# A two-pass attention over 12,544 keys: half of the maxima taken by copying scores to SBUF and folding them there

## The chip, the cores and the metric

One core of a Trainium2 chip runs the whole program, twelve layers in one launch. The metric is the device time of one execution in microseconds. Engines are named as in the profile: PE (TensorE), PEld (its weight loads), DVE (VectorE), ACT (ScalarE), POOL (GpSimd), SP (SyncE, which here only issues DMAs).

## The reference, cut to what matters

The model has four groups of a cross-attention, a self-attention and a feed-forward part. The change touches only two of the four cross-attentions, l0x and l3x. Both let 128 query rows look at 12,544 context rows with 16 heads of width 16:

```
q = x @ Wq + bq                      # 128 x 256, 16 heads of 16
k = ctx @ Wk + bk ; v = ctx @ Wv + bv  # 12544 x 256 each
s = q_h . k_h / 4                    # per head: 128 x 12544
o = softmax(s) @ v_h                 # per head: 128 x 16
x = x + concat(o) @ Wo + bo
```

l0x also bounds its scores and treats non-finite values apart, for which it needs the largest absolute value of the context (`absmax`, then `cabs`).

## The kernel before, in words

Both layers are written by the same five functions, `x16_sp`, `x16_act`, `x16_pe`, `x16_dve`, `x16_pool`, one per engine. Each engine runs its own list in order, and semaphores tie the lists together. The order is written out by hand.

**Pass one** makes keys and values and takes a bound of the scores for each query and head. It goes over 14 blocks of 896 context rows. For block b:

- SP loads two pieces of the transposed context (`load`, L320 and L321) into `d1`, `d2`, and stores finished keys and values to HBM (`store`, L327 and L329).
- ACT rounds the block to float16 (`split`, L369 and L370), POOL forms the rests (`low`, L649 and L650).
- PE makes eight *pieces*: four of keys (5 products of 448 columns each) and four of values (10, 10, 10 and 5 products of 256 columns), recorded at L205, into PSUM banks 4 to 7.
- ACT takes them out (`k_out` L376, `v_out` L382), DVE makes the low part of the keys (`k_low`, L565).
- PE then multiplies the float16 keys with `Qm`, a matrix of queries in which the rows of all other heads are zero, once for each head and each half of 448 keys: 32 products of 448 columns a block (L456), in 16 *sets* of two banks. Sets alternate between banks 0, 1 and banks 2, 3.
- DVE reduces each set to two columns of maxima (`reduce`, L556: 896 values per row from PSUM). PE may write set j only after the reduce of set j - 2.

Pieces of block b + 1 stand between the sets of block b: after every second set one piece. In l0x DVE also takes the absolute maxima of each context block (`take_abs`, L571, two reduces of 896 values from SBUF), with SP waiting for them before it reloads the buffer.

After the last block DVE gathers the maxima (L592), and builds with them rows that subtract the bound in pass two (L597 to L601).

**Pass two** goes over the keys twice, for eight heads each time, in 98 tiles of 128 keys: PE `scores` (L493), ACT `probs`, the exponential of 1024 values per row (L411), in l0x DVE `clamp` (L610), PE `gather` (L502). Probabilities lie in a ring `P16` of PR = 7 tiles. SP loads keys and values back, seven tiles at a time, into a ring of four.

Of the kernel before, what the change touches and what calls it, by code (L numbers as in the profile page):

```python
# [116 lines left out]
def program(nc, d, upto, known, found):  # L117
    ctx = ExitStack()
    with ctx:
# [120 lines left out]
        set_done, set_max, abs_done = sem("max_set_scores"), sem("max_set_taken"), sem("absmax_taken")  # L240
        s16_done, p16_done, clamp_done, u16_done = (sem("scores16"), sem("probs16"), sem("probs16_bounded"),
# [21 lines left out]
        maxes = area(24128, 2 * BLOCKS, 16)  # L263
        absmax = area(24576, 2, BLOCKS)
        att16, att16T, mean_o, U16T = area(21440, 256), area(21696, 256), area(21952, 256), area(22208, 512)
        PR = 7
        P16 = area(3072, PR, 1024)
        diag16 = [area(3072 + 1024 * i, 2048, dt=F16) for i in range(2)]
# [9 lines left out]
        flag = sb("flag", [128, 4])  # L278
        LOW, HIGH = 80.0, 60.0
# [31 lines left out]
        def x16_sp(l):  # L311
# [31 lines left out]
            for s in range(2 * BLOCKS):  # L343
# [14 lines left out]
                sp.dma_start(VS[:, r, :], Vd[b, half, :, :]).then_inc(kv_in[r], 16)  # L358

        def x16_act(S, l):  # L360
# [24 lines left out]
            def pieces(b, u, ahead=None):  # L385
                for p in range(4):
                    k_out(b, u, p)
                if ahead is not None:
                    split(ahead, 1 - u)
                for p in range(4, 8):  # L390
                    v_out(b, u, p)
# [3 lines left out]
            pieces(0, 0)  # L395
            with act.Fori(0, BLOCKS // 2 - 1) as k:
                for u in range(2):
                    pieces(k * 2 + (1 + u), 1 - u, k * 2 + (2 + u))
            pieces(BLOCKS - 1, 1)
# [4 lines left out]
            for half in range(2):  # L404
# [8 lines left out]
                tile_slots(act, TILES, 4 * PR, (probs, 0))  # L413

        def x16_pe(S, l):
# [65 lines left out]
            for half in range(2):  # L481
                base = t0 + half * TILES

                def scores(t, k):
                    s, n = half * BLOCKS + k // PR, slice(k % PR * 128, k % PR * 128 + 128)
                    u = (s + 1) % KEYS_RING
                    if k % PR == 0:
# [9 lines left out]
                def gather(t, k):  # L497
                    pe.wait_ge(clamp_done if i == 0 else p16_done, t + (1 + (half * TILES if i == 0 else base)))
                    for j in range(8):
                        c = 32 * (j % 4)  # L500
                        a = k % PR * 136 + j * 17
                        last = nc.tensor.matmul(ps[c:c + 17, 4 + half, j // 4 * 128:j // 4 * 128 + 128],  # L502
                                                VS[:, (half * BLOCKS + k // PR) % KEYS_RING, a:a + 17], P16[:, k % PR, j * 128:j * 128 + 128],
# [4 lines left out]
                tile_slots(pe, TILES, 4 * PR, (scores, 2), (gather, 0))  # L508
# [15 lines left out]
        def x16_dve(S, l):  # L524
# [29 lines left out]
            def reduce(b, j):  # L554
                dve.wait_ge(set_done, b * 16 + (j + 1 + 16 * b0))
                nc.vector.tensor_reduce(maxes[:, bass.ds(b * 2 + j // 8, 1), 2 * (j % 8):2 * (j % 8) + 2  # L556
                                              ].rearrange("p o h -> p (o h)"),
                                        ps[:, j % 2 * 2:j % 2 * 2 + 2, 0:448], AX, ALU.max).then_inc(set_max, 1)
# [9 lines left out]
            def take_abs(b, u):  # L568
                dve.wait_ge(block_in[u], (b - u) * 16 + 32)
# [1930 lines left out]
```

## Time and profile before

| | |
|---|---|
| median of 3 runs | 3432.78 us (3426.76 to 3443.47) |
| profiled execution | 3422.89 us, span 3421.1 us |
| PE busy | 2656.2 us, 78% |
| DVE busy | 1852.0 us, 54% |
| ACT busy | 1476.0 us, 43% |
| POOL busy | 482.9 us, 14% |
| mean granted clock of PE | 0.873 |
| l0x pass one, first reduce to last | 50 to 331 us |
| l0x pass two | 343 to 563 us |
| l3x pass one, first reduce to last | 2668 to 2927 us |
| l3x pass two | 2938 to 3158 us |

Busy shares are means over twelve unlike layers. What a change in one layer is worth is read from a stretch of that layer: the timeline there, and which engine is never idle in it. A duration in the timeline runs to the last result; the next instruction of the same engine may start a little before that, so the spacing of starts is what an instruction costs an engine that is always busy.

### The profile page before, as it was taken

The page shows a single profiled execution, that of the slowest core. Times are in us where ns is not written, and L with a number is a line of the kernel's source. Part 1 is how long each engine was busy: PE and PEld are TensorE (multiplying, and loading weights), DVE is VectorE, ACT ScalarE, POOL GpSimd, SP SyncE. Part 2 cuts the span into 40 slices and gives each one's busy share as a digit, 9 for nine tenths or more (in the row PEclk, how much of TensorE's full clock was granted, in tenths as well). Part 3 has the DMA queues.
Part 4 walks back from the last instruction along what each step waited for, and adds up shares of the span by engine and source line. Part 5 has one row for each costly group of instructions (what it writes and reads, how often), then busy time and mean ns, then how long its engine had stood idle before and what let it go on. Part 6 is the DMA issues. An engine that isn't in the chain of part 4 may idle for free.

```text
span 3421.1 us, 57369 instructions
## 1 busy us (share of the span) xinstructions
PE 2656.2 (78%) x21228; PEld 1612.0 (47%) x21228; DVE 1852.0 (54%) x2369; ACT 1476.0 (43%) x1954; POOL 482.9 (14%) x346
## 2 busy tenths in 40 slices
PE   5777998557768950288799999999983888899546
PEld 3332555541226630133377776777763344455324
DVE  7999664447763446599832322222225899200453
ACT  2222985018876600011166666666630333698000
POOL 1110000000000005200033333333310221000000
PEclk8998998565589965599999999999985999899778
DMA  3445774244200024311122222222202444775232
GB/s 139 132 132 156 143 148 101 92 165 121 81 4 0 0 85 126 102 37 44 40 73 69 73 70 69 70 72 70 73 22 98 132 150 135 162 149 109 77 86 88
DMA packets 199502, 316.13 MB, mean 92 GB/s; under 512 B 49412, under 2 KB 146904, under 8 KB 198120
## 3 DMA queue, kind: packets, MB, share of 16 engines
q1 hardware_dynamic: 194280, 297.91, 31.6%
q0 software_dynamic: 5120, 16.78, 1.7%
q8 instruction: 73, 1.20, 0.2%
q14 instruction: 29, 0.24, 0.0%
HBM read 261.51 MB, written 53.12 MB: 92 GB/s over the span
## 4 chain that ended last, share of the span: by engine, by line
PE 56%; DVE 25%; issue 9%; ACT 4%; DMA 2%; POOL 2%; DVEq 1%; SPq 0%; ACTq 0%; POOLq 0%
PE ps L205 25%; PE ps L830 11%; DVE big L556 7%; PE ps L502 6%; PE ps L493 6%; DVE newmax L907 4%; PE ps L456 2%; DVE big L565 1%; PE ps L1443 1%; POOL big L1834 1%; PE ps L194 1%; ACT big L1317 1%; PE ps L1115 1%; DMA big<-in_ctxT 1%; PE ps L2080 1%
## 5 line engine op out<-in xcount | busy, mean ns | idle before, releaser
L205 PE MATMUL ps<-big 128*128 128x512 f16 (+8 forms) x3708 | 753.5, 351 | 61.6 <-POOL big L650 42.0
L929 DVE TENSOR_TENSOR big<-big 128x1024 f16<-128x1024 f32 x196 | 240.2, 1226 | 587.6 <-ACT big L749 587.6
L205 PEld LDWEIGHTS ps<-big 128*128 128x128 f16 (+3 forms) x3708 | 381.1, 111 | 339.1 <-issue 53.0
L556 DVE TENSOR_REDUCE big<-ps 128x896 f32 (+1 forms) x448 | 462.0, 1083 | 14.0 <-PE ps L456 11.7
L830 PE MATMUL ps<-big 128*128 128x193 f16 x4704 | 424.4, 246 | 0.0
L830 PEld LDWEIGHTS ps<-big 128*128 128x128 f16 x4704 | 398.1, 97 | 46.8 <-DVE big L929 0.5
L411 ACT ACTIVATE big<-ps 128x1024 f32<-128x1024 f32 x392 | 400.4, 1024 | 37.9 <-PE ps L493 8.9
L953 POOL TENSOR_TENSOR big<-big 128x578 f16<-128x578 f32 x196 | 289.4, 1478 | 806.8 <-ACT big L755 806.8
L456 PE MATMUL ps<-big 128*128 128x448 f16 x896 | 255.9, 370 | 101.9 <-DVE big L556 96.3
L748 ACT ACTIVATE big<-ps 128x1024 f16<-128x1024 f32 x196 | 200.6, 1023 | 305.8 <-PE ps L205 305.8
L205 PE MATMUL ps<-big,weights_even 128*128 (+5 forms) x620 | 223.1, 465 | 114.3 <-ACT big L1289 48.8
L502 PE MATMUL ps<-big 128*17 128x128 f32 x6272 | 247.1, 275 | 1.8 <-DVE big L610 1.5
L493 PE MATMUL ps<-big 98*128 98x256 f16 x1568 | 238.5, 275 | 2.7 <-ACT big L411 2.7
L907 DVE TENSOR_REDUCE newmax<-ps 128x4 f32<-128x1792 f32 x112 | 218.8, 2023 | 4.1 <-PE ps L795 4.1
L749 ACT ACTIVATE big<-ps 128x1024 f32<-128x1024 f32 x196 | 200.0, 1021 | 0.0
L205 PEld LDWEIGHTS ps<-big,weights_even 128*128 128x128 bf16 (+3 forms) x620 | 69.7, 116 | 273.8 <-issue 200.8
L794 PE MATMUL ps<-big 128*128 128x448 f16 x448 | 161.0, 359 | 33.5 <-DVE newmax L907 27.4
L610 DVE TENSOR_SCALAR big<-big 128x1024 f32<-128x1024 f32 x196 | 136.1, 694 | 89.4 <-ACT big L411 89.4
L456 PEld LDWEIGHTS ps<-big 128*128 128x128 f16 x896 | 58.9, 98 | 260.0 <-DVE big L556 241.3
L502 PEld LDWEIGHTS ps<-big 128*17 128x17 f32 x6272 | 137.7, 96 | 84.5 <-issue 74.7
L493 PEld LDWEIGHTS ps<-big 98*128 98x128 f16 x1568 | 121.8, 97 | 95.3 <-issue 81.8
L795 PE MATMUL ps<-big 65*128 65x448 f16 x448 | 160.0, 357 | 0.0
(389 smaller groups left out, 2744.7 us busy)
## 6 DMA issues: line engine op xcount, KB each, us to landing
big<-in_ctx_tiles SPq DMA_DIRECT2D x196, 289.0 KB, 2.8
big<-keys_split SPq DMA_DIRECT2D x336, 112.0 KB
values<-big SPq DMA_DIRECT2D x28, 952.0 KB, 6.8
big<-values SPq DMA_DIRECT2D x56, 476.0 KB
keys_split<-big SPq DMA_DIRECT2D x56, 448.0 KB, 3.4
big<-in_ctxT SPq DMA_DIRECT2D x84, 224.0 KB
big<-in_l0f_w SPq DMA_DIRECT2D x16, 1024.0 KB, 7.7
big<-in_ctxT SPq DMA_DIRECT2D x28, 448.0 KB, 7.1
```

Source lines behind the costliest of these rows:

```text
L205: last = nc.tensor.matmul(out, a, b, start=(i == 0), stop=(i == len(pairs) - 1))
L411: nc.scalar.activation(P16[:, k % PR, :], psf[:, k % 2 * 1024:k % 2 * 1024 + 1024], ACT.Exp).then_inc(p16_done, 1)
L456: last = nc.tensor.matmul(ps[:, j % 2 * 2 + h % 2, 0:448], Qm[:, h * 128:h * 128 + 128], kh[:, u, h // 8, j // 8 * 448:j // 8 * 448 + 448] ...
L493: last = nc.tensor.matmul(ps[:, k % 2 * 2 + k4 // 2, k4 % 2 * 256:k4 % 2 * 256 + 256], KS[0:98, u, k4, n], Qst[0:98, a:a + 256], start=Tru ...
L502: last = nc.tensor.matmul(ps[c:c + 17, 4 + half, j // 4 * 128:j // 4 * 128 + 128], VS[:, (half * BLOCKS + k // PR) % KEYS_RING, a:a + 17], ...
L556: nc.vector.tensor_reduce(maxes[:, bass.ds(b * 2 + j // 8, 1), 2 * (j % 8):2 * (j % 8) + 2].rearrange("p o h -> p (o h)"), ps[:, j % 2 * 2 ...
L748: nc.scalar.activation(Ph[:, u, :], src, ACT.Exp).then_inc(ph_done, 1)
L749: nc.scalar.activation(P[:, u, :], src, ACT.Exp).then_inc(probs_done, 1)
L830: last = nc.tensor.matmul(ps[:, 4 + j // 2, j % 2 * 193:j % 2 * 193 + 193], part[:, u, j * 128:j * 128 + 128], src[:, 384:577], start=Fals ...
L907: nc.vector.tensor_reduce(newmax[:, u, 4 * g:4 * g + 4], ps[:, 4 * (g % 2):4 * (g % 2) + 4, 0:CHUNK], AX, ALU.max).then_inc(max_red_done, 1)
L929: nc.vector.tensor_tensor(Pl[:, u, :], P[:, u, :], Ph[:, u, :], ALU.subtract).then_inc(lo_done, 1)
L953: nc.gpsimd.tensor_tensor(parts[:, r, 1, :], packed[:, r, :], parts[:, r, 0, :], ALU.subtract).then_inc(tile_lo, 1)
```

## The change

Of the 16 sets of a block, DVE still reduces the even ones from PSUM (banks 0, 1). The odd ones (banks 2, 3) are now copied by ACT to SBUF as float16, scaled by 1/16 (`copy`), and DVE *folds* each copy into a running elementwise maximum `most` (`fold`), which is reduced once at the end of the pass. The sets' products read only the 64 rows that hold a head, so that the two products of a set use different halves of the array's rows. A block's loads are asked for ahead of the stores. The absolute maxima of l0x move to pass two: the context is loaded again into `dabs`, half a block at a time, and reduced between the clamps. `P16` shrinks to four tiles to make room. The layers' other work is the same.

```diff
+        copies, most = area(21440, 2, BK, dt=F16), area(22336, 8, 448, dt=F16)
-        PR = 7
+        PR = 4
+        dabs = area(7168, 2, BK)
...
                 if not first:
                     sp.wait_ge(split_ready["lo"], b + (b0 - 1))
-                    if i == 0:
-                        sp.wait_ge(abs_done, b * 2 - 2)
...
                 for u in range(2):
+                    load(k * 2 + (2 + u), u, False)
                     store(k * 2 + u, u)
-                    load(k * 2 + (2 + u), u, False)
...
+                if i == 0:
+                    if s >= 2:
+                        sp.wait_ge(abs_done, s - 1)
+                    sp.dma_start(dabs[:, s % 2, :], d["ctxT1" if half == 0 else "ctxR"][:, b * BK:b * BK + BK]
+                                 ).then_inc(abs_in[s % 2], 16)
...
+            def copy(b, q):
+                o = b * 8 + (q + 8 * b0)
+                act.wait_ge(set_done, b * 16 + (2 * q + 2 + 16 * b0))
+                if not isinstance(b, int) or b or q >= 2:
+                    act.wait_ge(set_folded, o - 1)
+                nc.scalar.activation(heads(copies[:, q % 2, :], 2), ps[:, 2:4, 0:448], ACT.Copy, scale=1.0 / 16
+                                     ).then_inc(set_copied, 1)
+
+            def block(b, u, more, ahead=None):
+                for q in range(8):
+                    copy(b, q)
+                    if more:
+                        (k_out if q < 4 else v_out)(b + 1, 1 - u, q)
+                    if q == 3 and ahead is not None:
+                        split(ahead, u)
...
-                    pe.wait_ge(set_max, b * 16 + (j - 1 + 16 * b0))
+                    pe.wait_ge(set_copied if j % 2 else set_max, b * 8 + (j // 2 + 8 * b0))
                 for h in range(2 * (j % 8), 2 * (j % 8) + 2):
-                    last = nc.tensor.matmul(ps[:, j % 2 * 2 + h % 2, 0:448], Qm[:, h * 128:h * 128 + 128],
-                                            kh[:, u, h // 8, j // 8 * 448:j // 8 * 448 + 448], start=True, stop=True)
+                    r = slice(h % 2 * 64, h % 2 * 64 + 64)
+                    last = nc.tensor.matmul(ps[:, j % 2 * 2 + h % 2, 0:448], Qm[r, h * 128:h * 128 + 128],
+                                            kh[r, u, h // 8, j // 8 * 448:j // 8 * 448 + 448], start=True, stop=True)
...
+            S.link(nc.vector.memset(most[:, :, :], -65504.0))
...
+            def fold(b, q):
+                o = b * 8 + (q + 8 * b0)
+                dve.wait_ge(set_copied, o + 1)
+                if not isinstance(b, int) or b or q >= 4:
+                    dve.wait_ge(set_folded, o - 3)
+                m = most[:, 2 * (q % 4):2 * (q % 4) + 2, :]
+                nc.vector.tensor_tensor(m, m, heads(copies[:, q % 2, :], 2), ALU.max).then_inc(set_folded, 1)
...
+            def block(b, u, more, first=False):
+                for q in range(8):
+                    reduce(b, q)
+                    if q:
+                        fold(b, q - 1)
+                    elif not first:
+                        fold(b - 1, 7)
+                    if more and 2 <= q < 6:
+                        k_low(b + 1, 1 - u, q - 2)
...
+            S.link(nc.vector.tensor_tensor(most[:, :, 0:224], most[:, :, 0:224], most[:, :, 224:448], ALU.max))
+            S.link(nc.vector.tensor_reduce(mhl[:, 0, 0:8], most[:, :, 0:224], AX, ALU.max))
...
+                    def turn(n, tiles):
+                        for k in range(tiles):
+                            clamp(n * TURN + k, k)
+                            if k % PER_BLOCK == 3:
+                                s = k // PER_BLOCK
+                                take_abs(n * KEYS_RING + (s + half * BLOCKS), s % 2)
```

DVE, l0x, the thirteenth block (written out behind the loop). The reduces are `big<-ps 128x2`, `k_low` is `128x448`, the fold `128x896`. Before:

```order
L556 TENSOR_REDUCE big<-ps 128x2 [waits max_set_scores] x4
L565 TENSOR_TENSOR big<-ps,big 128x448 [waits block_kv_stored1,k_hi]
L556 TENSOR_REDUCE big<-ps 128x2 [waits max_set_scores] x2
L565 TENSOR_TENSOR big<-ps,big 128x448 [waits k_hi]
L556 TENSOR_REDUCE big<-ps 128x2 [waits max_set_scores] x2
```

The same engine now, in the first block, third to fifth pair of sets:

```order
L578 TENSOR_REDUCE big<-ps 128x2 [waits max_set_scores]
L588 TENSOR_TENSOR big<-big 128x896 [waits max_set_copied]
L595 TENSOR_TENSOR big<-ps,big 128x448 [waits k_hi]
L578 TENSOR_REDUCE big<-ps 128x2 [waits max_set_scores]
L588 TENSOR_TENSOR big<-big 128x896 [waits max_set_copied]
```

Each second reduce has become a fold, one pair later than its set, and it waits for ACT instead of PE.

ACT, l0x, the last pieces taken out in pass one and what follows. Before:

```order
L376 ACTIVATE big<-ps 128x448 [waits block_kv_stored1,kv_piece]
L376 ACTIVATE big<-ps 128x448 [waits kv_piece] x3
L382 ACTIVATE big<-ps 128x32x16 [waits kv_piece] x3
L382 ACTIVATE big<-ps 128x16x16 [waits kv_piece]
L402 ACTIVATE big<-ps 2x512 [waits pe_steps] x4
```

ACT now, in the first block, around the split of a block ahead (L377, L378):

```order
L398 ACTIVATE big<-ps 128x896 [waits max_set_folded,max_set_scores]
L384 ACTIVATE big<-ps 128x448 [waits kv_piece]
L377 ACTIVATE big,sumc<-big 128x896 [waits kv_piece,ctx_block_loaded0]
L378 ACTIVATE big,sumc<-big 128x896
L398 ACTIVATE big<-ps 128x896 [waits max_set_folded,max_set_scores]
L390 ACTIVATE big<-ps 128x32x16 [waits kv_piece]
```

A copy (L398) now stands ahead of each piece that ACT takes out, and the split stands between two copies.

## Rows read from the trace of the kernel before

**Rows 1.** Page, part 4: the chain that ended last, by line.

```profile
PE ps L205 25%; PE ps L830 11%; DVE big L556 7%; PE ps L502 6%; PE ps L493 6%; DVE newmax L907 4%; PE ps L456 2%; DVE big L565 1%; PE ps L1443 1%; POOL big L1834 1%; PE ps L194 1%; ACT big L1317 1%; PE ps L1115 1%; DMA big<-in_ctxT 1%; PE ps L2080 1%
```

**Rows 2.** Timeline, l0x pass one (start us, us, engine, line, op, what, count, [idle before]).

```profile
206.06 1.26 PE L205 MATMUL ps<-big 128*128 128x256 f16 x10
...
209.06 2.07 DVE L571 TENSOR_REDUCE big<-big 128x896 f32 x2
...
211.04 7.24 DVE L556 TENSOR_REDUCE big<-ps 128x896 f32 x7
...
214.18 0.55 PE L456 MATMUL ps<-big 128*128 128x448 f16 x2 [0.45 <-DVE big L556]
...
214.56 1.11 PE L205 MATMUL ps<-big 128*128 128x448 f16 x5
...
218.21 0.61 DVE L565 TENSOR_TENSOR big<-ps,big 128x448 f16<-128x448 f32 x1
...
218.74 2.08 DVE L556 TENSOR_REDUCE big<-ps 128x896 f32 x2
```

**Rows 3.** Timeline: first reduce and what follows the last, l0x, then l3x.

```profile
50.21 4.08 DVE L556 TENSOR_REDUCE big<-ps 128x896 f32 x4 [3.17 <-PE ps L456]
...
331.05 0.90 DVE L592 TENSOR_REDUCE runmax<-big 128x16 f32<-128x448 f32 x1
...
2668.44 3.09 DVE L556 TENSOR_REDUCE big<-ps 128x896 f32 x3 [3.19 <-PE ps L456]
...
2926.74 0.90 DVE L592 TENSOR_REDUCE runmax<-big 128x16 f32<-128x448 f32 x1
```

**Rows 4.** Groups by form on ScalarE (xcount | busy us, mean ns | idle before).

```profile
L411 ACT ACTIVATE big<-ps 128x1024 f32<-128x1024 f32 x392 | 400.4, 1024 | 37.9 <-PE ps L493 8.9
...
L376 ACT ACTIVATE big<-ps 128x448 f16<-128x448 f32 x112 | 60.8, 543 | 202.4 <-PE ps L205 202.4
...
L369 ACT ACTIVATE big<-big 128x896 f16<-128x896 f32 x28 | 26.6, 949 | 63.7 <-DMA big<-in_ctxR 32.8 <-DVE big L552 30.9
```

**Rows 5.** Groups by form on VectorE, float16 in and out.

```profile
L601 DVE TENSOR_TENSOR big<-ident,mhl 128x2048 f16<-128x2048 f16 x4 | 9.2, 2293 | 0.1
...
L549 DVE TENSOR_SCALAR big<-big,consts 96x1024 f16<-96x1024 f16 x4 | 1.9, 483 | 0.1
```

**Rows 6.** POOL's two lines and VectorE meeting it (min/median/max ns; then timeline).

```profile
L649 POOL TENSOR_TENSOR big<-big x28: 1872/1882/1887, 35.1 to 2884.6; 128x896 f16<-128x896 f32 x28
...
L953 POOL TENSOR_TENSOR big<-big x196: 1203/1497/1757, 1680.2 to 2513.8; 128x578 f16<-128x578 f32 x196
...
2003.26 1.23 DVE L929 TENSOR_TENSOR big<-big 128x1024 f16<-128x1024 f32 x1 [3.00 <-ACT big L749]
...
2004.05 1.50 POOL L953 TENSOR_TENSOR big<-big 128x578 f16<-128x578 f32 x1 [2.66 <-ACT big L755]
```

**Rows 7.** Timeline, l1x: weight loads where 128-row and 64-row products alternate.

```profile
800.04 0.10 PEld L205 LDWEIGHTS ps<-big,weights_even 64*128 64x128 bf16 x1 [0.38 <-issue]
800.53 0.10 PEld L205 LDWEIGHTS ps<-big,weights_even 128*128 128x128 bf16 x1 [0.38 <-issue]
```

**Rows 8.** Timeline, l0x start: the memset of V2.

```profile
26.48 3.23 DVE L551 MEMSET big<- 128x3808 f32 x1 [0.86 <-DVE big L549]
```

**Rows 9.** Timeline, l0x pass two.

```profile
401.74 0.69 DVE L610 TENSOR_SCALAR big<-big 128x1024 f32<-128x1024 f32 x1 [0.41 <-ACT big L411]
402.25 0.61 PE L493 MATMUL ps<-big 98*128 98x256 f16 x4
...
402.79 0.63 PE L502 MATMUL ps<-big 128*17 128x128 f32 x16
```

**Rows 10.** Stretches: us, busy of PE, PEld, DVE, ACT, POOL, granted clock, DMA share, GB/s.

```profile
130.00:132.00 2.00, 1.80 (x8) 1.05 (x9) 1.87 (x3) 0.00 (x0) 0.00 (x0) 0.55 0.00 0
250.00:290.00 40.00, 30.91 (x174) 14.66 (x171) 39.83 (x44) 12.41 (x24) 6.89 (x5) 1.00 0.43 141
...
344.00:450.00 106.00, 105.24 (x1903) 62.95 (x1904) 66.66 (x96) 98.33 (x97) 0.00 (x0) 1.00 0.73 144
```

More of the change, by code:

```diff
@@ L278, in program @@
         flag = sb("flag", [128, 4])
+        TURN = KEYS_RING * PER_BLOCK
         LOW, HIGH = 80.0, 60.0
@@ L383, in v_out @@
                                      heads(ps[:, pieces_bank(p), 0:n * 256], n * 16), ACT.Copy).then_inc(v_done, 1)
[L385 to L391, printed above, removed]
+            def copy(b, q):
[12 more added lines that the diff above has]
+                        split(ahead, u)
             S.eng.wait_ge(*S.at("dve", "ready"))
@@ L394, in x16_act @@
             split(1, 1)
-            pieces(0, 0)
-            with act.Fori(0, BLOCKS // 2 - 1) as k:
+            for q in range(8):
+                (k_out if q < 4 else v_out)(0, 0, q)
+            block(0, 0, True, 2)
+            block(1, 1, True, 3)
+            with act.Fori(1, BLOCKS // 2 - 1) as k:
                 for u in range(2):
-                    pieces(k * 2 + (1 + u), 1 - u, k * 2 + (2 + u))
-            pieces(BLOCKS - 1, 1)
+                    block(k * 2 + u, u, True, k * 2 + (2 + u))
+            block(BLOCKS - 2, 0, True)
+            block(BLOCKS - 1, 1, False)
             for g in range(4):
@@ L507, in x16_pe @@
                                  skip_group_check=True)
-                tile_slots(pe, TILES, 4 * PR, (scores, 2), (gather, 0))
+                tile_slots(pe, TILES, TURN, (scores, 2), (gather, 0))
             S.eng.wait_ge(*S.at("dve", "UT"))
@@ L566, in k_low @@
                                         ALU.subtract).then_inc(kl_done, 1)
-            def take_abs(b, u):
-                dve.wait_ge(block_in[u], (b - u) * 16 + 32)
-                for k, src in enumerate((d1, d2)):
-                    nc.vector.tensor_reduce(absmax[:, k, bass.ds(b, 1)], src[:, u, :], AX, ALU.max,
-                                            apply_absolute_value=True).then_inc(abs_done, 1)
-            def block(b, u, more, ahead=None):
-                for j in range(16):
-                    reduce(b, j)
-                    if more and j in (3, 5, 7, 9):
-                        k_low(b + 1, 1 - u, (j - 3) // 2)
-                    if ahead is not None and i == 0 and j == 12:
-                        take_abs(ahead, u)
@@ L581, in x16_dve @@
-            if i == 0:
-                take_abs(0, 0)
-                take_abs(1, 1)
+            def block(b, u, more, first=False):
+                for q in range(8):
+                    reduce(b, q)
[5 more added lines that the diff above has]
+                        k_low(b + 1, 1 - u, q - 2)
             for p in range(4):
                 k_low(0, 0, p)
-            with dve.Fori(0, BLOCKS // 2 - 1) as k:
+            block(0, 0, True, True)
@@ L587, in x16_dve @@
+            block(1, 1, True)
+            with dve.Fori(1, BLOCKS // 2 - 1) as k:
                 for u in range(2):
-                    block(k * 2 + u, u, True, k * 2 + (2 + u))
+                    block(k * 2 + u, u, True)
             block(BLOCKS - 2, 0, True)
             block(BLOCKS - 1, 1, False)
-            dve.wait_ge(set_max, 16 * (b0 + BLOCKS))
-            S.link(nc.vector.tensor_reduce(runmax[:, :], maxes.rearrange("p c h -> p h c"), AX, ALU.max))
+            fold(BLOCKS - 1, 7)
@@ L611, in clamp, with take_abs @@
                                                 ).then_inc(clamp_done, 1)
-                    tile_slots(dve, TILES, 4 * PR, (clamp, 0))
+                    def take_abs(s, u):
+                        dve.wait_ge(abs_in[u], (s - u) * 8 + 16)
+                        nc.vector.tensor_reduce(absmax[:, bass.ds(s, 1)], dabs[:, u, :], AX, ALU.max,
+                                                apply_absolute_value=True).then_inc(abs_done, 1)
+                    def turn(n, tiles):
[4 more added lines that the diff above has]
+                                take_abs(n * KEYS_RING + (s + half * BLOCKS), s % 2)
+                    with dve.Fori(0, TILES // TURN) as n:
+                        turn(n, TURN)
+                    turn(TILES // TURN, TILES % TURN)
+                dve.wait_ge(abs_done, 2 * BLOCKS)
+                S.link(nc.vector.tensor_reduce(cabs[:, 0:1], absmax, AX, ALU.max))
                 S.link(nc.vector.tensor_reduce(flag[:, 0:2], sumc[:, :, :], AX, ALU.add))
```

32 lines of the change are left out of this document (19 added, 13 removed).

## The prediction

> **What bounds the kernel now.** I read the page's chain by line first: it is spread over twelve layers, but the reduces of pass one (L556, 7%) and the products of pass two (L502 and L493, 6% each) stand in it [rows 1]. Then the stretches, to see which engine is never idle. In pass one of l0x it is DVE, busy 39.83 of 40 us, while ACT is busy 12.41 and PE 30.91, at a granted clock of 1.00 [rows 10]. The timeline there gives what each instruction costs DVE, from start to start [rows 2]: a reduce (218.21 - 211.04)/7 = 1.02 us, two absolute maxima 211.04 - 209.06 = 1.98, a k_low 218.74 - 218.21 = 0.53. A block is then 16 x 1.02 + 4 x 0.53 = 18.4 us, in l0x 1.98 more, 20.4. From the first reduce to L592, 14 blocks of which the last has no k_low, it took 331.05 - 50.21 = 280.8 us in l0x and 2926.74 - 2668.44 = 258.3 in l3x [rows 3], which with 16 x 1.02 = 16.3 for the last leaves 20.3 and 18.6 for each other block. So pass one is DVE's instruction list, and only what shortens that list moves it. Pass two is another case: PE begins one tile's gather 0.54 us after its scores [rows 9] and repeats each 1.1 us, busy 105.24 of 106 us [rows 10].
>
> **The change, pass one, engine by engine.** I number the eight pairs of sets of a block q = 0 to 7.
>
> DVE loses 8 reduces (8.2 us) and, in l0x, the absolute maxima (1.98). It gains 8 folds of 896 float16 values from two SBUF inputs. No row has this operation. Upper end: L601, 2293 ns for 2048 [rows 5], and L929, 1.23 us for 1024 [rows 6], lie on 1.04 ns a value and 0.16 us fixed, which is 1.09 for 896. Lower end: L549, a float16 operation with one tensor input, 483 ns for 1024 [rows 5], is 0.42. I take 0.63, half that slope and the same fixed part: L549 at 16 bits is well under the clamp's 0.69 for 1024 values of 32 bits [rows 9], so width counts on this engine, and L601's inputs are both broadcasts, while the fold's are plain. Since starts overlap by 0.08 (2.08 for two reduces is 1.02 + 1.06), it costs DVE 0.55. DVE's list is 8 x 1.02 + 8 x 0.55 + 4 x 0.53 = 14.7 us, against 18.4 and 20.4.
>
> By the Trainium skill (VectorE: DVE Perf Modes, the perf-mode tier table) tensor_tensor on 16-bit SBUF operands runs at two values a cycle; its formula gives an estimate of 624 ns for 896. The sum is the same by it.
>
> ACT gains 8 copies of 896 values from PSUM: between L376, 543 ns for 448, and L411, 1024 for 1024 [rows 4], 0.92 us. With 8 pieces of about 0.54 and a split of 2 x 0.95 it is busy 7.4 + 4.3 + 1.9 = 13.6 us a block. Under DVE's list, but in order: a split of 1.9 us ahead of copy 4 holds up one set.
>
> PE. A product of 448 columns takes 0.19 us (1.11 for five with a tail of 0.17), one of 256 takes 0.108 (1.26 for ten) [rows 2]. The pieces stay, 20 x 0.19 + 35 x 0.108 = 7.6 us. The 32 products of the sets were 6.1 us. Now two of them use different rows. No row shows two row halves at once; bounds are no overlap (0.38 a set, as 214.18 to 214.56 [rows 2]) and full overlap (0.19). I take 0.24, since the 16 passes of a gather, four column strips, end within 0.63 us with tail [rows 9], 0.03 each for 128 columns where 448 take 0.19, that is 0.054: strips do run together. Against this, changing from 128-row to 64-row products costs: in l1x, where they alternate at half clock, weight loads stand 0.49 us apart [rows 7], 448 columns at 1.2 GHz are 0.37, so 0.12 each time. There are two changes in each q.
>
> The period of a block, q by q. With k_low (q = 2 to 5) DVE is last: 1.02 + 0.55 + 0.53 = 2.10, four times 8.4. In q = 0 and 1 DVE needs 1.57 and PE 0.12 + 0.48 + 0.12 + 0.95 = 1.67, but the next reduce also waits for the loop through one buffer, since DVE now has only banks 0 and 1: reduce 1.08, hand-over, mode change 0.12, set 0.24, tail 0.17, hand-over, together 1.7; two are 3.4. q = 6 has a value piece of 1.08, PE 1.8; q = 7 the loop, 1.7. Sum 15.3 us.
>
> Then POOL. Its two subtractions take 1.88 us each, always the same now [rows 6]. Where DVE has two SBUF inputs the two meet: L953 takes 1.20 us alone, but 1.50 where it starts at 2004.05 under a DVE instruction that ends at 2004.49 [rows 6]. So they don't share; one waits. Before, no DVE instruction of pass one had two SBUF inputs; the fold does, and may wait for up to 1.88 us, twice a block: 0 to 3.8 us. I take 0.8: a fold comes upon a running subtraction about once for each, waits 0.9 on average, and half of that falls in the slack of q = 6, 7, 0 and 1.
>
> The Trainium skill says of this (SBUF — State Buffer, Who interferes with whom) that the port pair is an exclusive lock held for the whole instruction and the second fully blocks. L953's row agrees, for POOL as the one that waits; that DVE waits for POOL no row shows.
>
> So 16.1 us a block, and 8 x 1.7 = 13.8 for the last: 13 x 16.1 + 13.8 = 223.1. l0x: 280.8 - 223.1 = -57.7. l3x: 258.3 - 223.1 = -35.2.
>
> Loads ahead of stores: a block's loads are issued a block earlier. SP's queue is not on the path of DVE's list, so nothing, and the cost is nothing while a block of 16 us covers 2.7 MB.
>
> **What is added on the path.** The memset of `most`, 3584 values by L551's 3.23 us for 3808 [rows 8], 3.04, with its link 3.5, ahead of "ready": twice 7.0. Behind the last set: a fold of 1792 values (1.1), a reduce of 1792 (2.0), three small ones (0.9), less L592 (0.90, [rows 3]): +3.1, twice 6.2. Pass two of l0x: each take_abs holds DVE for 0.99 us between two clamps. The next clamp would start at 401.74 and its gather at 402.79 [rows 9], a slack of 0.36 after its 0.69. It starts about 0.6 late, so PE loses 0.2 in each of 28: 5.6, bounded by 0 and 28. The ring of four: the gather at 402.79 ends at 403.42, and the exponential four tiles on starts about 401.74 + 3 x 1.1 = 405.0, 1.6 us later: nothing. DMA: half a block more each seven tiles, over a share of 0.73 [rows 10]; the ring is three blocks deep, nothing.
>
> **The sum.** -57.7 - 35.2 + 7.0 + 6.2 + 5.6 = -74.1. The profiled execution took 3422.9, so 3348.8. The median of the runs lies 9.9 above that execution; the same offset gives 3359.
>
> **Rivals.**
> - *The row halves don't overlap.* A set stays at 0.38 and the mode changes are paid in full: PE needs 1.95 in q = 0 and 1, 2.1 in q = 2 to 6, the block is about 17.0 with the stalls, +0.9 over 26 blocks, and the rest near the loop: 3383. For it: no row of two row halves. Against: the strips of the gather.
> - *No stall and no mode change costs.* DVE's list alone, 14.7: 1.4 x 26 less, 3323. For it: queues can absorb both. Against: 1.7 in the loop is longer than DVE's 1.57.
> - *The fold runs at one value a cycle, and POOL does not hold it.* DVE's list is 8.2 + 8.0 + 2.1 = 18.3. Pass one gains 26.7 and 4.2, the added work takes 18.8: 3421, no change. For it: L601, the only float16 operation with two tensors.
> - *The other side, slower: the same fold, and POOL holds it.* A full-rate fold has no slack, so each of POOL's subtractions costs its 0.8 or more: 19.9 a block, 13 x 19.9 + 17 = 275.7, which is -5.1 and +17.4, with 18.8 on top +31: 3464. It decides for slower once a block takes more than 18.9 us: (280.8 + 258.3 - 18.8 - 28)/26.
> - *Pass two or the clock gives it back.* The clock fell to 0.55 for 2 us after a wait of PE behind the absolute maxima [rows 10]; the same behind each split, and a stall of a whole take_abs in pass two, would add up to 40: 3400.
>
> **How the numbers follow.** The forecast has 0.55, no overlap 0.22, no cost at all 0.08, full-rate fold 0.07 free and 0.05 held, giving back 0.03. The likeliest is 3359, by itself 3340 to 3376. The range leaves out the two full-rate cases and part of the lowest: 3325 to 3402. What this measurement can tell from no change is 0.5%, 17 us: faster 0.88, within 0.07, slower 0.05.
>
> **What would show it.** The fold's row near 0.63 us and not 1.0; a period of 16 us in both layers, alike, where they were 20.3 and 18.6; the fold's start late only beside L649 and L650's successors; set products starting in twos, and ACT near 14 us busy a block; in l0x pass two 28 spots where a gather starts 0.2 late. I am wrong if the period is above 17.5 or if l0x and l3x differ by over 1 us a block, which would mean that ACT or POOL, not DVE and PE, sets it.

## The result: 2.2% faster, the sum met and one of its terms not

| | before | after |
|---|---|---|
| median | 3429.77 us (3422.61 to 3443.47) | 3351.45 us (3344.62 to 3359.05) |
| profiled execution | 3422.89 us, span 3421.1 us | 3353.05 us, span 3350.9 us |
| mean granted clock of PE | 0.873 | 0.863 |
| DVE busy | 1852.0 us | 1784.4 us |
| ACT busy | 1476.0 us | 1670.0 us |

The ratio is 0.9777, 95% interval 0.9757 to 0.9797. Forecast were 3359 us as a median and 3348.8 for the profiled execution, which took 3353.05.

The two profiled executions, cut at the same instructions:

| stretch (us) | before | after | difference | forecast |
|---|---|---|---|---|
| start to the first reduce, l0x | 50.2 | 54.7 | +4.5 | +3.5 |
| pass one, l0x | 280.8 | 209.6 | -71.2 | -57.7 |
| its end to the first exponential, l0x | 12.45 | 16.85 | +4.4 | +3.1 |
| pass two, l0x (to the copy of U) | 220.3 | 225.7 | +5.4 | +5.6 |
| from there to the first reduce, l3x | 2104.6 | 2108.3 | +3.7 | +3.5 |
| pass one, l3x | 258.3 | 233.4 | -24.9 | -35.2 |
| its end to the first exponential, l3x | 11.85 | 15.25 | +3.4 | +3.1 |
| pass two, l3x | 218.3 | 218.35 | 0 | 0 |
| the rest | 264.2 | 268.7 | +4.5 | 0 |
| sum | | | -70.2 | -74.1 |

Pass one gained 96.1 us where 92.9 was forecast, but the two layers differ by 23.8 us, and the forecast had them alike. That is the question of the experiments.

The page of the kernel after, the chain that ended last by line:

```profile
PE ps L205 25%; PE ps L876 12%; PE ps L523 5%; PE ps L514 5%; DVE big L578 4%; DVE newmax L953 4%; DVE big L588 3%; PE ps L1489 2%; POOL big L1880 1%; PE ps L194 1%; ACT big L1363 1%; ACT big L431 1%; PE ps L1161 1%; PE ps L2126 1%; DMA big<-in_ctxT 1%
```

The reduce had 7% of the chain [rows 1]; it now has 4% (L578) and the fold 3% (L588): the same engine, with a shorter list. Lines have moved: L578 is the reduce, L588 the fold, L595 k_low, L398 the copy on ACT, L477 the products of the sets, L695 and L696 POOL's two subtractions.

What a line of the kernel after took over the whole run (min/median/max ns):

```profile
L588 DVE TENSOR_TENSOR big<-big x224: 606/615/2318, 57.3 to 2847.9; 128x896 f16<-128x896 f16 x112
...
L695 POOL TENSOR_TENSOR big<-big x28: 1871/1884/2227, 39.8 to 2810.7; 128x896 f16<-128x896 f32 x28
```

The fold's median is 0.615 us (forecast 0.63), the copy's 0.917 (0.92). But some fold took 2.318 us, and POOL's subtraction, always 1.88 before [rows 6], took up to 2.23.

VectorE in one period of l0x, from one fold beside the split to the next, kernel after:

```profile
202.10 1.07 DVE L578 TENSOR_REDUCE big<-ps 128x896 f32 x1
203.10 0.77 DVE L588 TENSOR_TENSOR big<-big 128x896 f16<-128x896 f16 x1
...
205.47 1.09 DVE L578 TENSOR_REDUCE big<-ps 128x896 f32 x1
...
207.13 1.09 DVE L578 TENSOR_REDUCE big<-ps 128x896 f32 x1
...
210.87 1.08 DVE L578 TENSOR_REDUCE big<-ps 128x896 f32 x1
...
212.93 1.08 DVE L578 TENSOR_REDUCE big<-ps 128x896 f32 x1
213.93 0.61 DVE L588 TENSOR_TENSOR big<-big 128x896 f16<-128x896 f16 x1
...
215.99 0.78 DVE L588 TENSOR_TENSOR big<-big 128x896 f16<-128x896 f16 x1
...
217.22 1.07 DVE L578 TENSOR_REDUCE big<-ps 128x896 f32 x1
```

Pairs with k_low repeat after 212.93 - 210.87 = 2.06 us, those without after 207.13 - 205.47 = 1.66 (1.69 at most), and the period is 217.22 - 202.10 = 15.12 us. Two folds of a period take 0.77 or 0.78 in place of 0.61. Twelve and a half such blocks in one stretch of the same kernel (us, busy of PE, PEld, DVE, ACT, POOL, granted clock, DMA share, GB/s):

```profile
60.00:250.00 190.00, 163.00 (x1100) 72.41 (x1100) 188.50 (x253) 164.00 (x250) 53.34 (x24) 1.00 0.55 176
```

VectorE is idle for 1.5 of 190 us, hardly more than before [rows 10], while PE and ACT are now both at 86%.

POOL in the same place, kernel after:

```profile
214.06 2.22 POOL L695 TENSOR_TENSOR big<-big 128x896 f16<-128x896 f32 x1 [10.68 <-ACT big L378]
```

In l0x the fold of 213.93 has begun when the subtraction is issued at 214.06. The subtraction takes 2.22 and not 1.88, and the fold is as short as ever.

The same place in l3x, kernel after, VectorE, POOL and TensorE together:

```profile
2722.65 1.08 DVE L578 TENSOR_REDUCE big<-ps 128x896 f32 x1
...
2725.67 1.88 POOL L695 TENSOR_TENSOR big<-big 128x896 f16<-128x896 f32 x1 [12.69 <-ACT big L378]
2725.72 2.32 DVE L588 TENSOR_TENSOR big<-big 128x896 f16<-128x896 f16 x1
...
2727.50 2.26 POOL L696 TENSOR_TENSOR big<-big 64x896 f16<-64x896 f32 x1
2728.49 1.07 DVE L578 TENSOR_REDUCE big<-ps 128x896 f32 x1
...
2729.62 0.55 PE L477 MATMUL ps<-big 64*128 64x448 f16 x4 [1.60 <-DVE big L578]
...
2739.45 1.08 DVE L578 TENSOR_REDUCE big<-ps 128x896 f32 x1
```

Here the subtraction begins 0.05 us ahead of the fold, takes its plain 1.88, and the fold takes 2.32 = 0.61 + 1.7. The reduce behind it is late, and PE stands 1.60 us for the bank that this reduce frees. The period in l3x is 2739.45 - 2722.65 = 16.8 us, 1.7 longer than in l0x.

That happens in twelve of the fourteen blocks, since the last two have no split beside them: 12 x 1.67 = 20.0 us. The other 3.8 of the 23.8 are the clock. In four of the twelve blocks (periods of 17.5 to 17.8 us) the granted clock falls to 0.50, the lower of PE's two levels (1.2 of 2.4 GHz), for a short stretch around the stall, and VectorE then waits about 1 us for PE. One of the four, the stretch and then VectorE:

```profile
2695.00:2698.00 3.00, 2.93 (x14) 1.48 (x14) 2.77 (x5) 0.92 (x1) 0.22 (x1) 0.50 0.00 0
```

```profile
2698.78 1.09 DVE L578 TENSOR_REDUCE big<-ps 128x896 f32 x1 [1.01 <-PE ps L477]
```

In l0x of this execution the clock stays at 1.00 through the blocks with a split.

What differs between the layers ahead of that place is one thing in the code: in l0x ACT's two split activations also keep a sum (`accum_out`), in l3x they don't.

### The profile page after: what moved, and what is told of

Same layout as the page of the kernel before. It is cut to its first block, busy times and chain, and to the rows that moved or that the text cites. A ratio compares the mean times of both kernels' runs of the same rounds, so it can differ in the third digit from the quotient of the medians.

```text
span 3350.9 us, 57782 instructions
## 1 busy us (share of the span) xinstructions
PE 2587.1 (77%) x21227; PEld 1569.3 (47%) x21228; DVE 1784.4 (53%) x2379; ACT 1670.0 (50%) x2178; POOL 496.8 (15%) x346
## 4 chain that ended last, share of the span: by engine, by line
PE 54%; DVE 25%; issue 10%; ACT 5%; DMA 2%; POOL 2%; DVEq 1%; SPq 0%; ACTq 0%; POOLq 0%
PE ps L205 25%; PE ps L876 12%; PE ps L523 5%; PE ps L514 5%; DVE big L578 4%; DVE newmax L953 4%; DVE big L588 3%; PE ps L1489 2%; POOL big L1880 1%; PE ps L194 1%; ACT big L1363 1%; ACT big L431 1%; PE ps L1161 1%; PE ps L2126 1%; DMA big<-in_ctxT 1%
## 5 line engine op out<-in xcount | busy, mean ns | idle before, releaser
L205 PEld LDWEIGHTS ps<-big 128*128 128x128 f16 (+3 forms) x3708 | 363.3, 110 | 382.7 <-issue 122.6
L431 ACT ACTIVATE big<-ps 128x1024 f32<-128x1024 f32 x392 | 400.2, 1024 | 44.6 <-PE ps L514 17.7
L876 PEld LDWEIGHTS ps<-big 128*128 128x128 f16 x4704 | 398.1, 97 | 46.8 <-DVE big L975 0.5
L578 DVE TENSOR_REDUCE big<-ps 128x896 f32 (+1 forms) x224 | 242.9, 1084 | 15.5 <-PE ps L477 11.3
L523 PE MATMUL ps<-big 128*17 128x128 f32 x6272 | 247.1, 275 | 5.1 <-DVE big L640 1.4
L514 PE MATMUL ps<-big 98*128 98x256 f16 x1568 | 239.5, 276 | 2.4 <-ACT big L431 2.4
L398 ACT ACTIVATE big<-ps 128x896 f16<-128x896 f32 x224 | 205.1, 916 | 66.0 <-PE ps L477 35.1
L477 PE MATMUL ps<-big 64*128 64x448 f16 x896 | 133.7, 369 | 83.8 <-DVE big L578 72.1
L840 PE MATMUL ps<-big 128*128 128x448 f16 x448 | 161.2, 360 | 33.3 <-DVE newmax L953 27.2
L523 PEld LDWEIGHTS ps<-big 128*17 128x17 f32 x6272 | 137.8, 97 | 89.7 <-issue 71.2
L514 PEld LDWEIGHTS ps<-big 98*128 98x128 f16 x1568 | 122.4, 98 | 95.8 <-issue 82.2
L588 DVE TENSOR_TENSOR big<-big 128x896 f16<-128x896 f16 x224 | 163.5, 731 | 0.0
```

The lines of the kernel that those rows point to most:

```text
L205: last = nc.tensor.matmul(out, a, b, start=(i == 0), stop=(i == len(pairs) - 1))
L398: nc.scalar.activation(heads(copies[:, q % 2, :], 2), ps[:, 2:4, 0:448], ACT.Copy, scale=1.0 / 16).then_inc(set_copied, 1)
L431: nc.scalar.activation(P16[:, k % PR, :], psf[:, k % 2 * 1024:k % 2 * 1024 + 1024], ACT.Exp).then_inc(p16_done, 1)
L514: last = nc.tensor.matmul(ps[:, k % 2 * 2 + k4 // 2, k4 % 2 * 256:k4 % 2 * 256 + 256], KS[0:98, u, k4, n], Qst[0:98, a:a + 256], start=Tru ...
L578: nc.vector.tensor_reduce(maxes[:, bass.ds(b * 2 + q // 4, 1), 2 * (q % 4):2 * (q % 4) + 2].rearrange("p o h -> p (o h)"), ps[:, 0:2, 0:44 ...
L588: nc.vector.tensor_tensor(m, m, heads(copies[:, q % 2, :], 2), ALU.max).then_inc(set_folded, 1)
```

## The experiments

Pass one of every run goes from its first reduce to the first instruction behind the last set's reduce or fold; the kernel after has 209.6 (l0x) and 233.4 us (l3x).

### The sums kept in both layers

```
-  sums = (dict(accum_out=sumc[:, k, bass.ds(b, 1)]) if i == 0 else {} for k in range(2))
+  sums = (dict(accum_out=sumc[:, k, bass.ds(b, 1)]) for k in range(2))
```

> l3x's split keeps its two sums as l0x's does (they are not used there): ACT is busy 0.2 us longer twice a block, and POOL's subtractions start later. Theory A (the first subtraction of l3x starts 0.05 us ahead of a fold, which then waits all of its 1.88 us, while in l0x the fold is ahead): no fold of l3x above 1.0 us, the period of l3x goes from 16.8 to about 15.1, the whole some 22 us shorter than the changed kernel, about 3330. Rival B (l3x is slower by its granted clock of 0.97 or by ACT being late): more work for ACT cannot help, period 16.8 or longer, time 3351 or more.

Measured: 3322.82 us (3319.68 to 3330.77), ratio 0.9699 (0.9683 to 0.9715). Pass one took 209.7 us in both layers. The folds and POOL in this kernel (the first line counts all folds, the others are the timeline of VectorE and POOL in l3x):

```profile
L588 DVE TENSOR_TENSOR big<-big x224: 608/617/784, 56.7 to 2826.9; 128x896 f16<-128x896 f16 x112
...
2716.64 0.62 DVE L588 TENSOR_TENSOR big<-big 128x896 f16<-128x896 f16 x1
...
2716.78 2.22 POOL L695 TENSOR_TENSOR big<-big 128x896 f16<-128x896 f32 x1 [10.68 <-ACT big L378]
```

No fold above 0.784 us is left in either layer, and POOL's subtraction is now the one that waits in l3x too (2.22), issued 0.14 us after a fold's start. Work was added to ACT, and pass one of l3x became 23.7 us shorter. The four short stretches at a clock of 0.50 are gone as well, so they came with the stall and were not a cause of their own.

### The sums kept in neither layer

This kernel leaves the context's two sums out of l0x, so what is computed from them is missing; in their place one memset fills the sums ahead of "ready", which lies before the first reduce. The rest is the changed kernel.

> The mirror of the run with sums in both layers: l0x leaves out the sums of the context (they serve only where a result is not finite), so that ACT's split is 0.2 us shorter twice. Theory A: l0x now has l3x's order, POOL's first subtraction ahead of the fold, folds of 2.3 us, a period of 16.8, pass one 233 us instead of 209.6, the whole near 3375. Rival B: less work on ACT helps or does nothing: l0x stays at 210 us or less.

Measured: 3374.46 us in one execution; pass one 232.3 us in l0x and 233.4 in l3x. The place in l0x in this kernel (POOL, then the fold; L590 and L697 are its numbers for L588 and L695):

```profile
196.95 1.88 POOL L697 TENSOR_TENSOR big<-big 128x896 f16<-128x896 f32 x1 [12.69 <-ACT big L378]
196.99 2.32 DVE L590 TENSOR_TENSOR big<-big 128x896 f16<-128x896 f16 x1
```

The same picture as l3x: POOL 0.04 us ahead, the fold 2.32. So the layer is not the cause. Short stretches at a clock of 0.50 are now in l0x as well, three of them beside four in l3x. The two runs are mirror images: either layer can be put in either course.

### POOL held back by another means

```
+  if i == 1:
+      nc.gpsimd.tensor_tensor(pause[:, bass.ds(b * 64, 64)], d1[:, u, 0:64], d1[:, u, 64:128], ALU.subtract)
   nc.gpsimd.tensor_tensor(l1[:, u, :], d1[:, u, :], h1[:, u, :], ALU.subtract)
```

> In l3x POOL does a subtraction of 64 values into a spare tile ahead of its two (some 0.15 us), and ACT is as in the changed kernel. Theory A: the fold gets ahead of POOL, and the period of l3x falls to about 15.2, as with the sums, so 3330. If the small subtraction itself meets the fold, the fold waits 0.1 us and no more. Rival B: nothing or 0.15 us a block more, 3351 to 3354. Rival C (it is the split's length on ACT and not POOL's start): 3351.

Measured: 3333.22 us (3323.2 to 3337.56), ratio 0.9737 (0.972 to 0.9753); pass one 209.9 and 213.0 us. In l3x, POOL and then the fold of this kernel:

```profile
2710.13 0.73 POOL L697 TENSOR_TENSOR pause<-big 128x64 f32 x1 [10.61 <-ACT big L379]
2710.82 1.88 POOL L698 TENSOR_TENSOR big<-big 128x896 f16<-128x896 f32 x1
...
2712.12 1.06 DVE L589 TENSOR_TENSOR big<-big 128x896 f16<-128x896 f16 x1
```

The small subtraction is caught behind the first fold, the large one starts 0.69 us after it and ends 0.58 us into the next fold, which takes 1.06, so 0.45 more, where 0.1 at most was expected. The time moved with POOL's start and not with ACT's sums: the stall is what is left of POOL's instruction when the fold comes.

### POOL's subtractions replaced by memsets

This kernel leaves the low parts of the context out: POOL subtracts 8 values and fills the rest with two memsets.

> POOL's two subtractions are replaced by one of 8 values and two memsets of the same area, so the low parts of the context are left out of keys and values. POOL then reads next to nothing. Theory A, that fold and subtraction meet at their reads: every fold is 0.61 us, also those that start under a memset, and both layers have 14.95 us a block, pass one near 207 us. Rival: any POOL instruction holds DVE, writing ones too: folds of up to the memset's length remain. Rival B (nothing to do with POOL): l3x stays at 16.8.

Measured: 3318.27 us in one execution; pass one 207.3 and 207.6 us, a period of 14.95, and no fold above 0.639 us. VectorE and POOL of this kernel, in l3x and then in l0x:

```profile
2714.43 0.64 DVE L588 TENSOR_TENSOR big<-big 128x896 f16<-128x896 f16 x1
...
2714.53 0.84 POOL L696 MEMSET big<- 128x888 f16 x1
```

```profile
195.47 0.83 POOL L697 MEMSET big<- 64x896 f16 x1
196.14 0.62 DVE L588 TENSOR_TENSOR big<-big 128x896 f16<-128x896 f16 x1
```

That gives POOL's whole price by subtraction: 15.12 - 14.95 = 0.17 us a block in l0x and 16.8 - 14.95 = 1.85 in l3x. A memset of POOL, which reads no SBUF, met the fold in both orders. In l3x it starts 0.10 us behind the fold and takes its 0.84 all the same, where a subtraction 0.13 us behind a fold took 2.22 for 1.88. In l0x the fold starts while the memset has 0.16 us to run and takes 0.62. So neither held the other; a fold that starts at the head of a memset doesn't occur in this run.

### The products over 128 rows again

```
-  r = slice(h % 2 * 64, h % 2 * 64 + 64)
+  r = slice(0, 128)
```

> The products of the sets read all 128 rows again, with the change's copies and folds. If row halves overlap as the trace now suggests (four products in 0.55 us with tail) each pair of sets takes 0.38 us more, and the two changes of form, 0.2 us together, go: net +0.2 a pair on PE. Where PE and DVE end together (q = 0, 1, 6, 7) that is up to 0.8 us a block, about +15 to +25 us in all with the meeting of fold and subtraction moved, so 3355 to 3375. The rival: the mode changes cost as much as the overlap gives: 3351 within 5.

Measured: 3342.95 us (3340.67 to 3348.17), ratio 0.9765 (0.9749 to 0.9781). Pass one 220.1 and 218.9 us: l0x is 10.5 us longer without the row halves, l3x 14.5 shorter. TensorE in l3x of this kernel:

```profile
2714.41 0.93 PE L477 MATMUL ps<-big 128*128 128x448 f16 x4 [0.37 <-DVE big L578]
2715.18 1.11 PE L205 MATMUL ps<-big 128*128 128x448 f16 x5
2716.29 0.93 PE L477 MATMUL ps<-big 128*128 128x448 f16 x4
```

And TensorE in l0x of the kernel after:

```profile
206.62 0.55 PE L477 MATMUL ps<-big 64*128 64x448 f16 x4
...
207.10 1.12 PE L205 MATMUL ps<-big 128*128 128x448 f16 x5
```

Four products of 128 rows hold PE for 2715.18 - 2714.41 = 0.77 us, which is 4 x 0.19. Four of 64 rows end within 0.55 with tail, so two times 0.19: the halves overlap fully. The next kind of product starts 0.48 after them, so the change back costs 0.48 - 0.38 = 0.10. With 128 rows the pair takes 2716.29 - 2714.41 = 1.88 us (1.84 in the pairs behind it) and not 1.66. In l3x that shift of phase put POOL behind the fold: no fold of this run is above 0.783 us. So row halves are worth about 10 us a layer against a pass one without the stall (218.9 against 209.7), and in the kernel as changed they cost l3x more than that through POOL. Over both layers they bring nothing: 439.0 us of pass one with 128 rows, 443.0 with the halves, and the intervals of the two ratios overlap.

### The row halves alone, in the kernel before

> The kernel before with the 64-row products alone, everything else as it was. VectorE's list sets the block of 20 us there, so halves of rows that overlap on TensorE should give nothing: 0 to 2 us off, near 3428, with pass one at 280.8 and 258.3 us as before. If TensorE's products set any part of that block, pass one is shorter by up to the 10.5 us that the 128-row products cost in the changed kernel.

Measured: 3427.83 us in one execution, beside 3424.25 for the kernel before. Pass one took 286.2 us in l0x (+5.4) and 253.5 in l3x (-4.8). A stretch of this kernel in pass one of l0x (us, busy of PE, PEld, DVE, ACT, POOL, granted clock, DMA share, GB/s):

```profile
60.00:320.00 260.00, 191.37 (x1089) 81.16 (x1087) 250.32 (x274) 76.75 (x148) 44.62 (x24) 0.91 0.39 126
```

And the same stretch of the kernel before:

```profile
60.00:320.00 260.00, 201.98 (x1105) 96.01 (x1103) 256.43 (x279) 76.53 (x148) 44.64 (x24) 0.98 0.41 133
```

The total is that of DVE's list, as expected, but the two parts are not nothing. In l3x, at a clock of 1.00 in both kernels, a block took 18.27 us in place of 18.60, so PE had set a little of it. In l0x a PE with less to do was granted 0.91 in place of 0.98, and DVE then stood 9.7 us of 260 where it had stood 3.6. The trace ties the two together: the six waits of VectorE above 0.7 us in l0x behind its first reduce (0.72 to 1.24 us, all for PE) lie in stretches at a clock of 0.50, and so do the three of the kernel before (0.73 to 0.75). Why the clock fell more often in this execution no run shows.

### Stores ahead of loads again, in the kernel after

```
 for u in range(2):
-    load(k * 2 + (2 + u), u, False)
     store(k * 2 + u, u)
+    load(k * 2 + (2 + u), u, False)
```

> SP issues a block's stores ahead of the next load again, as in the kernel before, with all else of the change. My prediction gave this part nothing. By the trace ACT would ask for the split at 1.9 us x 3.5 = 6.6 us after the store could be issued, and a load issued behind it lands 8 to 9 us after. So theory: each split waits 2 us for its load, and the period grows by 1 to 2 us, 3351 + 20 to 50. Rival: ACT has slack and nothing moves.

Measured: 3451.96 us in one execution, slower than the kernel before. Pass one took 275.9 and 275.0 us, 66.3 and 41.6 more than after, over twice what was expected at most. ScalarE's split over 12 blocks of this kernel's l0x, then one place of it:

```profile
L377 ACT ACTIVATE big<-big 128x896 f16<-128x896 f32 x12 | 11.4, 949 | 45.6 <-DMA big<-in_ctxR 45.6
```

```profile
224.33 1.17 SPq L324 DMA_DIRECT2D big<-in_ctxR  x1
...
230.68 0.95 ACT L377 ACTIVATE big<-big 128x896 f16<-128x896 f32 x1 [3.87 <-DMA big<-in_ctxR]
...
233.49 1.60 DVE L588 TENSOR_TENSOR big<-big 128x896 f16<-128x896 f16 x1 [2.73 <-ACT big L398]
233.51 0.56 PE L477 MATMUL ps<-big 64*128 64x448 f16 x2 [4.39 <-ACT big L398]
```

And SyncE and ScalarE in the kernel after:

```profile
209.60 1.19 SPq L324 DMA_DIRECT2D big<-in_ctxR  x1
...
227.14 0.94 ACT L377 ACTIVATE big<-big 128x896 f16<-128x896 f32 x1
```

Asked for behind the store, the load of `ctxR` is issued at 224.33 and its split can begin 6.35 us later, with ACT 3.87 us idle for it. Asked for ahead, 17.5 us lie between issue and split. The set's copy stands behind the split in ACT's list, so DVE waits 2.73 and PE 4.39 us behind the same load. The block takes 20.6 us (store of 219.96 to store of 240.59 in the trace), 5.5 longer, and the wait for the load is half of that. The fold of 233.49 now starts under a subtraction of POOL and takes 1.0 us more. Around PE's wait the granted clock is 0.50 in each block, so ten products take 2.32 us (at 234.00) where they took 1.27, and VectorE waits 1.33 and 0.45 us more for PE. With what follows from it, the load-ahead, priced at nothing, carries 108 us of pass one.

### Loads ahead of stores alone, in the kernel before

> The kernel before with this one part of the change: a block's loads asked for ahead of the stores. Theory: DVE's list sets the block there (39.83 of 40 us busy) and ACT's wait for the load is hidden, so nothing, 3425 within 10, with ACT's 33 us of waits for loads gone. Rival: the 1.0 us hiccups of three blocks in l0x come from loads and go too, 3 us.

Measured: 3428.06 us in one execution, beside 3428.83 for the kernel before; pass one 280.1 and 258.3 us, as it was (280.8 and 258.3). ScalarE's split over 12 blocks of l0x, this kernel and then the kernel before:

```profile
L369 ACT ACTIVATE big<-big 128x896 f16<-128x896 f32 x12 | 11.3, 942 | 0.0
```

```profile
L369 ACT ACTIVATE big<-big 128x896 f16<-128x896 f32 x12 | 11.4, 950 | 18.6 <-DMA big<-in_ctxR 18.6
```

ACT's wait for the load is gone (18.6 us to none) and no time with it, since DVE's list of 20.3 us covered it. Two blocks of l0x are still 1 us longer than the rest (21.3 and 21.2 us), both with a stretch at a clock of 0.50, so the loads were not the cause of such blocks. The two runs together: the same edit is worth nothing under a list of 20 us and 108 us under one of 15.

### The absolute maxima left out of pass two

This kernel leaves out the absolute maxima and sets what is computed from them to a constant.

> The absolute maxima of the second stage and the loads that they read are left out in pass two of both changed layers (the scale is set to a constant instead), the rest is the changed kernel. If the 28 taken maxima of the first layer cost 0.2 us each beyond what was due in their place, pass two of l0x is about 5.6 us shorter (225.7 us from the first exponential to the copy of U, now near 220) and the run near 3346. If what lengthened pass two is something else, such as the clock or the loads of the ring of four, pass two stays at 225 to 226 us.

Measured: 3347.05 us in one execution; pass two of l0x took 220.6 us, so the 28 of them cost 5.1, 0.18 each. One place in the kernel after, VectorE (L645 is the maximum) and TensorE (L523 is the gather):

```profile
301.72 1.08 DVE L645 TENSOR_REDUCE big<-big 128x896 f32 x1
302.15 0.63 PE L523 MATMUL ps<-big 128*17 128x128 f32 x16
...
303.45 0.63 PE L523 MATMUL ps<-big 128*17 128x128 f32 x16
```

The gather due at 302.15 + 1.105 = 303.26 starts at 303.45, 0.2 late. This run also began pass two 1.5 us sooner after pass one, which is the clock (below).

### The two best parts together

Sums in both layers, and the "ready" that the first block waits for signalled ahead of the memsets of V2 and `most`:

```
+  S.link(nc.vector.memset(r3[64:66, :, :], 1.0), "ready")
   S.link(nc.vector.memset(V2[:, :, :], 1.0))
   S.link(nc.vector.memset(most[:, :, :], -65504.0))
-  S.link(nc.vector.memset(r3[64:66, :, :], 1.0), "ready")
```

> The changed kernel with l3x's sums kept, and with the memsets of V2 and most behind the signal ready in both layers, where DVE waits 9.98 us for ACT's first piece. Theory: each layer's start is 3.23 + 3.05 us and two links (0.9) shorter, 7 us twice, so some 14 us under the run with the sums alone: 3309. Rival: the start waits for the DMA of the first block or for ACT's table anyway, and only part of it shows: 3316 to 3323.

Measured: 3305.77 us (3301.09 to 3313.34), ratio 0.964 (0.9613 to 0.9667). VectorE at the start of l0x, this kernel:

```profile
32.56 3.04 DVE L574 MEMSET big<- 128x3584 f16 x1 [0.81 <-DVE big L573]
37.64 0.62 DVE L595 TENSOR_TENSOR big<-ps,big 128x448 f16<-128x448 f32 x1 [2.03 <-ACT big L384]
```

And the kernel after:

```profile
46.32 0.62 DVE L595 TENSOR_TENSOR big<-ps,big 128x448 f16<-128x448 f32 x1 [9.98 <-ACT big L384]
```

The two memsets (6.3 us, 7.9 with their gaps) now run beside the first block's split and pieces, and VectorE waits 2.03 us for ACT where it waited 9.98. The first reduce comes at 44.6 us and not 54.7, and pass one is 209.8 and 209.7 as with the sums alone. Against the kernel before that is 3.6%, where the change as made has 2.2%.

## Why the prediction held, and where it did not

The forecast of the whole was met partly by luck. Pass one of l0x came out 13.5 us better than forecast and pass one of l3x 10.3 us worse, and the two nearly cancel. With both layers in l3x's course the kernel took 3374.46 us, with both in l0x's 3322.82, which lies below the range. And one of the prediction's own signs of being wrong came true: the two layers differ by 16.8 - 15.1 = 1.7 us a block, more than the 1 us that it allowed.

- **DVE's list set pass one, and the change shortened it: right.** DVE is idle for 1.5 of 190 us in l0x, and the period fell from 20.3 to 15.1 us. In the kernel before neither the loads nor the row halves alone moved the total, as a list on one engine says; that nothing else moves pass one was a little too strong, since the row halves gave l3x 4.8 us and cost l0x 5.4.
- **The fold at 0.63 us, 0.55 of DVE's time: right** (0.615; start to start 0.53). The Trainium skill's tier table (VectorE: DVE Perf Modes), with its estimate of 624 ns, agrees. Both rivals of a full-rate fold fall.
- **A set at 0.24 us, a mode change at 0.12: a little too dear.** Full overlap gives 0.19, and the change back to 128 rows cost 0.10. The loop through one buffer, priced at 1.7, took 1.66 to 1.69. ACT, forecast at 13.6 us a block, was busy 164.0 of 190 us, which is 13.1 in 15.12.
- **POOL's stall, 0.8 us a block in both layers alike: the step that failed.** It was 0.17 in l0x and 1.85 in l3x, so the mean, 1.0, is near the term and neither layer is. The step assumed that a fold comes upon a running subtraction at a random moment and that slack takes half. But the loop is periodic: it falls on the same moment in each block, and 0.05 us of order between the two instructions decides which of them waits. The bound (0 to 3.8 a block) held both. The sign for layers that differ was read as ACT or POOL setting the block; that is so for POOL in l3x, while l0x goes by VectorE and PE.
- **The port pair as an exclusive lock: right, and now seen both ways.** The prediction could show it for POOL as the one that waits. In l3x the subtraction keeps its 1.88 us and the fold of 2.32 us shows DVE waiting for all but 0.1 us of the rest of it, so the two don't share. The Trainium skill says the same (SBUF — State Buffer, Who interferes with whom): the port pair that both use is an exclusive lock.
- **The thirteen blocks and the last, by layer.** Without POOL's subtractions the thirteen blocks took 193.0 us in l0x and 193.2 in l3x, where 13 x 15.3 = 198.9 was forecast: 5.9 and 5.7 better. The stall, forecast at 13 x 0.8 = 10.4 us a layer, was by the difference to that run 2.5 in l0x and 26.0 in l3x, 3.8 of it the four stretches at the low clock. The last block took 14.1 for 13.8. So l0x gained 71.2 us and not 57.7, and l3x 24.9 and not 35.2.
- **Loads ahead of stores at nothing: right against the kernel before, wrong as a reason.** The prediction named DVE's list as the cover and said that a block of 16 us covers the traffic; it weighed the bytes, and not that a load asked for behind the store is issued only 6.35 us before its split. With the cover shortened by the same change, the edit was what kept the gain. Had it not been part of the change, the result would have been slower than before.
- **Memsets and tail, +7.0 and +6.2: about right** (+4.5, +3.7, +4.4 and +3.4 us, in all 16.0 for 13.2). In l0x the clock took part of it: behind PE's wait of 11.34 us for these instructions, the two products of L527 took 2.05 us, where they took 1.10 before, and the eight of L514 1.86 for 1.04. With the maxima of pass two left out the wait was as long and the two took 1.10. The stretch at these products, first in the kernel after, then in that one (busy of PE, PEld, DVE, ACT, POOL, granted clock, DMA share, GB/s):

```profile
278.00:281.00 3.00, 2.75 (x7) 1.32 (x8) 0.00 (x0) 0.10 (x1) 0.00 (x0) 0.50 0.55 145
```

```profile
277.50:279.50 2.00, 1.70 (x10) 1.08 (x10) 0.00 (x0) 0.28 (x2) 0.00 (x0) 1.00 1.04 165
```

  The clock stood at 0.50 in the one and at 1.00 in the other, so some 1.5 us here are not in every execution. The rival that the clock gives the gain back, up to 40 us, was priced far too high: it cost these 1.5 us and the 3.8 in l3x.
- **take_abs at 0.2 us each: right** (0.18 by its removal). **The ring of four and the DMA share at nothing: right**: pass two of l3x, which has that ring and no maxima, took 218.35 us and 218.3 before.
- **The rest of the program, +4.5 us, was not forecast.** The change does not touch these lines. The same stretch, from the copy of U in l3x to the end, is 264.2 in the kernel before, 268.7 after, 267.8 with the sums in both layers and 264.1 in the best version. The kernel before with its loads moved, an edit outside this stretch, has 268.0 there, so the stretch varies by as much without the change, and no cause is claimed.
- **The rival "the row halves don't overlap", 3383, was priced too high** as well as wrong: with 128 rows, and so no mode change either, the whole took 3342.95.

## What to carry to other kernels

When a change gives an engine with two SBUF inputs a place beside POOL, look in the trace which of the two starts first, by hundredths of a microsecond. In a periodic loop the order is the same in every block, so one layer may pay the stall every time and the other never; 0.4 us more work ahead of POOL was worth 24 us here. When one engine's list covers everything, price the small edits not against the old list but against the new one: the same reordering of loads was worth nothing under 20 us a block and 108 us under 15, as a wait of one engine set off others. And fill memory behind the first thing that others wait for, not ahead of it.

## What the hardware showed that was not expected

- Two products on the two halves of the rows overlap fully: 4 of 448 columns in 0.55 us with tail, against 0.93 over all rows. Going back to 128-row products costs 0.10 us.
- A fold that comes 0.05 us after a POOL subtraction waits for nearly the whole of it (2.32 us in place of 0.61), and is served between two of POOL's instructions, though the second of them was ready: the second then takes 2.26 us for 1.88.
- A memset of POOL (0.84 us) and a fold neither held nor were held, in either order.
- With the row halves alone in the kernel before, PE had less to do in l0x and its granted clock was 0.91 and not 0.98; pass one there was 5.4 us longer.
- A stall of 1.7 us a block brought short stretches at a granted clock of 0.50 in four blocks of twelve, each worth about 1 us; without the stall there were none.
